# Attention and FFN block: the queries written once, by one VectorE instruction from a double-buffered guarded copy

## The diff under test

The copy `q8s` gets two buffers, and `queries` writes only it. `shift_queries` reads it and writes `qa` once, as copy x gamma of the keys + shift. The wait for the projections that read `qa` before moves along with the write. `queries` now waits for what was done with the same buffer two pairs earlier, in place of one pair earlier. So that the second buffer fits, the scratch for GpSimd's DMA descriptors is set to 8192 bytes per partition (it was the default of 16384).

```diff
--- before.py
+++ after.py
@@ -90,7 +90,7 @@
 
 
 def build_nc():
-    nc = bass.Bass("TRN2", target_bir_lowering=False)
+    nc = bass.Bass("TRN2", target_bir_lowering=False, dynamic_dma_scratch_size=8192)
 
     def dram(n, shape, dt_=F32):
         return nc.dram_tensor(n, shape, dt_, kind="ExternalInput").ap()
@@ -141,7 +141,7 @@
         sq = [sb("sq%s" % n, [128, 512], BF16) for n in "qk"]
         lnv = sb("lnv", [128, 1024], F32)
         nrm = sb("nrm", [128, 512], BF16)
-        q8s = sb("q8s", [128, 512], BF16)
+        q8s = [sb("q8s%d" % i, [128, 512], BF16) for i in range(2)]
         bd = sb("bd", [128, 512], BF16)
         crep = sb("crep", [128, 512], BF16)
 
@@ -359,7 +359,7 @@
                 e.wait_ge(s_q8s, n + 1)
                 e.wait_ge(s_bd, n + 1)
                 for i in range(4):
-                    m = e.matmul(d1[:, i * 128:(i + 1) * 128], q8s[:, i * 128:(i + 1) * 128],
+                    m = e.matmul(d1[:, i * 128:(i + 1) * 128], q8s[n % 2][:, i * 128:(i + 1) * 128],
                                  bd[:, i * 128:(i + 1) * 128], start=True, stop=True)
                 m.then_inc(s_gd, 1)
                 free["d1"] = (s_cr, n + 1)
@@ -638,17 +638,12 @@
                 e.tensor_mul(nrm, z_buffer(n, 0), half(lnv, 0)).then_inc(s_nq, 1)
 
             def queries(n):
-                g, c = n // 8, n % 8
                 e.wait_ge(s_nq, n + 1)
-                if n:
-                    e.wait_ge(s_gd, n)
-                e.tensor_scalar(out=q8s, in0=nrm, scalar1=gq8, scalar2=bq8,
+                if n >= 2:
+                    e.wait_ge(s_gd, n - 1)
+                    e.wait_ge(s_qp, n - 1)
+                e.tensor_scalar(out=q8s[n % 2], in0=nrm, scalar1=gq8, scalar2=bq8,
                                 op0=ALU.mult, op1=ALU.add).then_inc(s_q8s, 1)
-                e.wait_ge(s_q8s, n + 1)
-                if g >= 2:
-                    e.wait_ge(s_proj, 8 * (g - 1))
-                mark(e.tensor_scalar(out=qa[g % 2][:, c, :], in0=q8s, scalar1=gk, scalar2=None,
-                                     op0=ALU.mult))
 
             def keys(n):
                 g, c = n // 8, n % 8
@@ -690,9 +685,13 @@
                     op=ALU.add).then_inc(s_cr, 1)
 
             def shift_queries(n):
-                q = qa[n // 8 % 2][:, n % 8, :]
+                g, c = n // 8, n % 8
                 e.wait_ge(s_C, n + 1)
-                e.tensor_add(q, d1, q).then_inc(s_qp, 1)
+                e.wait_ge(s_q8s, n + 1)
+                if g >= 2:
+                    e.wait_ge(s_proj, 8 * (g - 1))
+                e.scalar_tensor_tensor(out=qa[g % 2][:, c, :], in0=q8s[n % 2], scalar=gk, in1=d1,
+                                       op0=ALU.mult, op1=ALU.add).then_inc(s_qp, 1)
 
             def v_evict(u, g, i, hf):
                 e.wait_ge(s_V, u + 1)
```

## The program it belongs to

```python
def attn(x, W_qkv, b_qkv, q_gamma, q_beta, k_gamma, k_beta, W_out, b_out):   # H = 16, D = 64, WINDOW = 512
    b, s, e = x.shape
    qkv = (x @ W_qkv + b_qkv).reshape(b, s, 3, H, D).transpose(2, 0, 3, 1, 4)
    q, k, v = (qkv[0], qkv[1], qkv[2])
    q = _layernorm(q, q_gamma, q_beta)                 # over D, eps 1e-5
    k = _layernorm(k, k_gamma, k_beta)
    scores = jnp.einsum('bhqd,bhkd->bhqk', q, k) / math.sqrt(D)
    masked = (col > row) | (row - col >= WINDOW)
    scores = jnp.where(masked[None, None], -jnp.inf, scores)
    out = jnp.einsum('bhqk,bhkd->bhqd', softmax(scores), v)
    return out.transpose(0, 2, 1, 3).reshape(b, s, e) @ W_out + b_out

def ffn(x, w_int8, weight_scale, bias):
    x_norm = x * rsqrt(mean(x^2) + 1e-6)
    scale = 127.0 / clip(absmax(x_norm), 1e-5)
    x_q = clip(round(x_norm * scale), -128, 127) / scale
    return einsum('bsd,od->bso', x_q, w_int8 * weight_scale) + bias

x = _layernorm(x + attn(x, ...))
x = _layernorm(x + ffn(x, ...))
```

## Where the time went without the edit

| | before |
|---|---|
| time, median of 3 runs | 567.8 us (567.13 to 569.61) |
| profiled execution, slowest core | 565.7 us |
| spans of the 8 cores | 561.1 to 565.7 us |
| PE busy | 458.0 us, 81% |
| VectorE (DVE) busy | 423.9 us, 75% |
| ScalarE (ACT) busy | 376.3 us, 67% |
| GpSimd (POOL) busy | 369.1 us, 65% |

### One profiled run, no edit

How to read it: one execution, slowest core, us unless ns; L and a number is a source line. 1 busy time by engine, 2 the same in 40 slices (tenths; PEclk the granted TensorE clock), 3 DMA queues, 4 the chain that set the end, 5 groups by cost and what they waited for, 6 DMA issues and landing times.

```text
span 565.7 us, 9811 instructions; the slowest of 8 cores (561.1 to 565.7 us)
## 1 busy us (share of the span) xinstructions
PE 458.0 (81%) x2546; PEld 201.7 (36%) x2546; DVE 423.9 (75%) x693; ACT 376.3 (67%) x542; POOL 369.1 (65%) x422
## 2 busy tenths in 40 slices
PE   0676877878799898889999898989999896697683
PEld 0232333333344343334444343434444342233231
DVE  3579887574656888976777888977768988846894
ACT  1234566774757878766667888867667788573663
POOL 3255779654777778775777777785777877647331
PEclk9899899999999999999999999999999999889999
DMA  8698243994000001432220100031220011132203
GB/s 163 167 212 166 96 112 92 197 184 87 2 1 1 3 19 20 94 94 75 75 76 0 20 20 1 20 102 68 75 75 2 19 20 20 44 125 75 75 0 148
DMA packets 22291, 40.24 MB, mean 71 GB/s; under 512 B 13664, under 2 KB 15968, under 8 KB 20576
## 3 DMA queue, kind: packets, MB, share of 16 engines
q1 hardware_dynamic: 18864, 28.63, 15.5%
q0 software_dynamic: 3376, 11.01, 12.4%
HBM read 39.11 MB, written 8.39 MB: 84 GB/s over the span
## 4 chain that ended last, share of the span: by engine, by line
PE 35%; DVE 23%; issue 19%; ACT 14%; POOL 4%; DMA 3%; DVEq 1%; ACTq 0%; POOLq 0%; SPq 0%
PE d L344 9%; PE d L385 6%; PE ov L449 5%; PE d L410 4%; PE d L398 4%; DVE nrm L661 3%; PE sc L427 2%; ACT zbq L970 2%; ACT zbk L970 2%; ACT rec L1000 2%; ACT rec L998 2%; DVE vt L701 2%; DVE qa L710 2%; DMA xT<-xT 2%; DVE xh L771 1%
## 5 line engine op out<-in xcount | busy, mean ns | idle before, releaser
L1185 POOL TENSOR_TENSOR pT<-pT,cb_s 128x256 bf16<-128x256 bf16 x176 | 152.8, 879 | 62.4 <-ACT pT L990 62.2
L990 ACT ACTIVATE pT<-sc 128x1024 bf16<-128x1024 f32 x136 | 138.2, 1020 | 41.9 <-PE sc L427 41.0
L344 PE MATMUL d<-xT,wqk_s 128*128 128x512 bf16 x464 | 111.2, 383 | 26.9 <-ACT zbq L970 19.9
L449 PE MATMUL ov<-pT,vt 128*128 128x512 bf16 (+1 forms) x448 | 79.4, 300 | 6.4 <-POOL pT L1185 5.0
L344 PEld LDWEIGHTS d<-xT,wqk_s 128*128 128x128 bf16 x464 | 41.5, 98 | 84.3 <-issue 43.7
L1211 POOL TENSOR_SCALAR bd<-kT,hv 128x63 bf16<-128x63 bf16 (+1 forms) x128 | 60.6, 489 | 8.6 <-DVE kT L666 8.6
L385 PE MATMUL d<-wv_s,xT 128*128 128x512 bf16 x224 | 53.3, 381 | 8.6 <-ACT zbk L970 8.6
L449 PEld LDWEIGHTS ov<-pT,vt 128*128 128x128 bf16 x448 | 41.8, 98 | 49.2 <-issue 14.7
L710 DVE TENSOR_TENSOR qa<-ov,rec 64x512 bf16<-64x512 f32 x64 | 43.9, 686 | 19.1 <-ACT rec L1003 18.0
L1164 POOL TENSOR_TENSOR sqq<-zbq 128x512 bf16<-128x512 bf16 x31 | 36.4, 1175 | 32.7 <-ACT zbq L970 32.7
L1218 POOL TENSOR_TENSOR xh<-xh,fb_s 128x1024 f32<-128x1024 f32 x16 | 34.0, 2127 | 34.5 <-DVE q L762 20.2
(11 more groups left out here) (110 smaller groups left out, 759.2 us busy)
## 6 DMA issues: line engine op xcount, KB each, us to landing
xh<-wqk SPq DMA_DIRECT2D x8, 1024.0 KB, 8.0
xh<-x SPq DMA_DIRECT2D x16, 512.0 KB, 3.3
out<-xh SPq DMA_DIRECT2D x16, 512.0 KB, 2.8
xT<-xT POOLq DMA_DIRECT2D x3, 1024.0 KB, 13.0
wv_s<-wv POOLq DMA_DIRECT2D x2, 1024.0 KB, 15.2
wo_s<-wo POOLq DMA_DIRECT2D x1, 2048.0 KB, 24.1
wf_s<-w POOLq DMA_DIRECT2D x1, 2048.0 KB, 19.1
xT<-xT POOLq DMA_DIRECT2D x2, 512.0 KB, 9.8
```

The lines of the kernel that those rows point to most:

```text
L344: m = e.matmul(z_bank(n, i), wqk[:, c, k, i * 128:(i + 1) * 128], xT[g % 2][:, k, :], start=(k == 0), stop=(k == 7))
L449: m = e.matmul(ov[h][:, q0 * 128:(q0 + nq) * 128], vt[:, slot, c, 64 * h:64 * h + 128], pT[k % 4][:, h * 512 + col:h * 512 + col + nq * 12 ...
L990: e.activation(out=pT[k % 4], in_=sc[k % 2], func=AF.Exp).then_inc(s_exp, 1)
L1185: return e.tensor_mul(both(t, c0, c1), both(t, c0, c1), mb)
```

## On the chip

The edit hardly moved the run time (-0.47%).

The changed kernel took 565.61 us (median of 6 runs, 564.59 to 568.63) against 568.27 us for the kernel before (6 runs beside them). The ratio is 0.9953, 95% interval 0.9933 to 0.9973: 2.7 us or 0.47% faster.

The account below looks back on a forecast made before the run. The prediction took the kernel to alternate between steps held by TensorE's matmuls through bank d0 and steps held by VectorE. A net 0.35 us on 11 steps gave 567.8 - 3.9 = 563.9 us, predicted as 564.0, range 560.5 to 567.7.

Parts of the forecast that it names:

- Faster by over 0.5%: Outcome class for the whole kernel's time: more than 0.5% faster than before, given a chance of 0.57.
- the case that was given 0.34: Outcome class for the whole kernel's time: within 0.5% of the kernel before, chance 0.34.
- 0.42 us is what a late step can gain: Steps held by VectorE: removed pass started 0.42 us before the keys' multiplication, so the keys come that much earlier.
- the net gain of a late step: Steps held by VectorE: 0.42 us gained less 0.07 us for the fused instruction, net 0.35 us each.
- The 11 steps: Steps where ScalarE waited for the normalised keys, 15.7 us in all; at 0.35 us each, 3.9 us of path.
- The 0.07 us for the fused instruction: VectorE, ahead of the keys: scaling with addition, nearest row 748 ns, replaces the 680 ns addition, 0.07 us more.
- less is gained where ScalarE or TensorE soon hold the step: Late steps: less than the summed gain if ScalarE or TensorE soon holds them instead; no size given.
- free nothing and hold nothing: Two buffers and later wait for the projections: no gain or loss, both conditions being met a step earlier.
- The strongest rival: GpSimd's descriptors no longer fit; it stands before its masks up to 24.1 us, about 588 us; chance one in twelve.

## Afterwards

### Why the prediction was right, and what of its sum was not

**Direction and size.** Forecast were 567.8 - 3.9 = 563.9 us, given as 564.0 us with a range of 560.5 to 567.7; measured were 565.61 us, 2.7 us (0.47%) below the kernel before in the same runs. The range held it. Faster by over 0.5% had the best chance, 0.57; the median came out just inside the half per cent, the case that was given 0.34.

**The main cause of the measured time** is that VectorE no longer runs a 442 ns pass between the guarded copy of the queries and the keys' multiplication, for which ScalarE waited before it could evict the next keys. Before, ScalarE waited 11 times, 15.7 us in all, until VectorE had read the key buffer; after, never. With the pass kept in full and only moved behind the keys, the kernel took 566.8 us against 568.77 for the kernel before (ratio 0.9962); with the fused instruction in place and a pass of the same size put back ahead of the keys, it took 569.71 us (ratio 1.0018, interval 1.0000 to 1.0036). The place is what counts, not the 12.4 us of VectorE's busy time that the change took away. Of the 32 pairs of heads, each a step of the kernel, ten are 0.20 to 0.40 us shorter, 2.60 us in all, and these ten lose their gain when the pass is put back.

**"0.42 us is what a late step can gain": the number held, the reason didn't.** The prediction took it from the distance between the start of the removed pass and that of the keys' multiplication, in one late step. VectorE in fact got 1.10 us earlier with the keys (2.75 us from the copy's start before, 1.65 after). Besides the pass's place, the keys' multiplication itself shrank from 1.52 to 0.97 us. Before, GpSimd's squares of the queries, which TensorE sums for their variance, started at 325.73 and the multiplication 0.10 us later, at 325.83, and it ended 0.54 us after GpSimd had (326.81 to 327.35). After, it starts at 324.80, ahead of the squares (325.19), and ends 0.54 us after GpSimd's masking of the exponentials, which ran until 325.23. The Trainium skill, page "SBUF — State Buffer", section "Who interferes with whom", says that a VectorE instruction with two SBUF inputs contends with a GpSimd instruction that reads SBUF, that the port pair they share is an exclusive lock, and that issue order decides who blocks. This trace agrees nearly in full: of the 0.68 us that the multiplication took alone, 0.54 were left when GpSimd ended, and GpSimd's squares took 1.49 us where they started behind it and 1.08 where it started behind them. Of the 1.10 us only 0.41 could be used, as TensorE's matmul of the next keys ends then (2.87 us from the queries' eviction to the keys' instead of 3.28). That the two numbers agree is chance.

**The term that was mis-sized is the net gain of a late step.** 0.42 - 0.07 = 0.35 us on 11 steps made 3.9 us. The 11 steps were the right ones, pairs 10 to 13, 18 to 21 and 25 to 27 (counted from 0), and they are shorter by 2.95 us: 0.27 us each. The 0.07 us for the fused instruction was right in size (738 ns against 680), but isn't what was lost, since VectorE now has 0.6 us to spare there. What was given back lies with GpSimd, in one late step 0.21 of the 0.41 us: GpSimd's squares of the queries now start behind the keys' multiplication and take 1.49 us instead of 1.08, so ScalarE's next pass, which needs their sum from TensorE, starts 0.79 us after the keys' eviction and not 0.58. The collision of VectorE and GpSimd changed sides. The prediction's sentence that less is gained where ScalarE or TensorE soon hold the step was right in kind, but put no number on it.

**What the prediction left out: 0.60 us lost in two pairs.** Pairs 8 and 22 take 0.35 and 0.25 us longer, on all 8 cores. Timeline of VectorE in pair 22 on one core, before:

```profile
381.17 0.67 DVE L679 TENSOR_REDUCE gmax<-d 128x8 f32<-128x504 f32 x1
382.00 0.69 DVE L686 TENSOR_TENSOR crep<-d,gmax 128x512 bf16<-128x512 f32 x1 [0.17 <-DVE gmax L679]
```

and after:

```profile
380.62 0.67 DVE L674 TENSOR_REDUCE gmax<-d 128x8 f32<-128x504 f32 x1
381.81 0.69 DVE L681 TENSOR_TENSOR crep<-d,gmax 128x512 bf16<-128x512 f32 x1 [0.53 <-DVE gmax L674]
```

The second instruction waits for the first, 0.17 us before and 0.53 after, and nothing else that it needs came later. In pair 8 it is the eviction of the values that starts 0.35 us later behind its matmul. With only the second buffer and the halved scratch, without the fused instruction, pair 22 took 15.29 us too (15.04 before), and another pause of this size appeared in pair 17. With the pass put back in the changed kernel, and all else of the change in place, pairs 8 and 22 had the times of before; with the guarded copy's pass cut short they had them too, and pair 17 took 0.35 us longer. So neither the fused instruction nor the second buffer nor the scratch makes these pauses by itself: they come and go with small changes of the program.

The traces point to the loading of VectorE's program.
Pair 25 belongs to the same account. Before, VectorE paused there for 0.26 us, 0.55 to 0.59 us ahead of such a transfer, and behind the pause the removed pass ran into GpSimd's squares and took 1.21 us. The pair was 0.35 us shorter in each kernel that lacked the pause or had no pass ahead of the keys, so in it the pass alone wasn't the cause. The pairs sum to -2.60 - 0.35 + 0.60 = -2.35 us, near the 2.7 us of the timed runs; start and tail differ by up to 2 us between the cores of one execution, and hide the rest.

**The two buffers "free nothing and hold nothing".** For the steps this held: with the second buffer and the halved scratch alone the ten late pairs kept their times, pair 11 within 0.05 us. For the total it isn't shown. The kernel before with these two alone took 570.01 us against 568.77 (ratio 1.0020, 1.0006 to 1.0035), a loss of about 1.1 us of which 0.42 us is located, in pairs 17 and 22. Whether the halved scratch has a part in it stays open: no run measured it without the second buffer, nor the changed kernel with the full scratch, beside which the second buffer has room too.

**The strongest rival, a smaller scratch that holds GpSimd up until the output weights land (588 us), didn't come.** The weights landed after 25.3 us on the slowest core (24.1 before), the two other kernels with the small scratch and a full copy of the queries ran within 2 us of the kernel before, and the pairs from 3 on, in which those weights land, kept their times.

### What to carry to other kernels

Price a removed instruction by what stands right behind it and who waits for that, not by its own time: moved behind the keys instead of removed, this pass gave most of the gain. Then look at what takes over at that point (here a matmul that ends 0.41 us earlier), and cap the gain by it. Where two engines slow each other in this place, shifting one changes which of them pays, so follow both up to the next wait. Differences of 0.2 to 0.4 us in single steps can also come from pauses that shift with the program, so look for them on all cores before a gain or a loss is put down to the change.

### What the runs showed of the hardware

- A `tensor_tensor` of VectorE with both inputs in SBUF, 0.68 us alone, took 1.52 us, and up to 2.16 us, when GpSimd's passes were running. Of the keys' multiplications that took over 0.75 us, all 112 on the 8 cores before ended 0.54 to 0.56 us after a GpSimd instruction had ended, whatever they had started at; in the changed kernel 80 of 88 did, and 8 ended 0.70 to 0.72 us after one.
- It worked the other way too: GpSimd's squares took 1.04 us alone, 1.08 us where the multiplication started behind them and 1.49 us where it had started before them.
- In one late step a pass over an eighth of the columns beside GpSimd's masks took 0.47 us against 0.58 for the full one, so cutting work there saved little.
- VectorE sometimes paused for about 0.35 us more between two instructions without a wait that would explain it, at the same place in every core. Where such a pause was exposed, the step was 0.17 to 0.35 us longer, and 0.55 to 1.90 us after it an 8 KB transfer of the instruction queue began, one of those that come about every 128 VectorE instructions.
